# Attention: two GpSimd pieces of a weight split move from slot 8 of a group to slots 1 and 2 of the next

### Which function is being tuned?

```python
x = x + jnp.tanh(g_xattn[0]) * _L0_xattn_ref(_layernorm(x), ctx_1024, ctx_1024, ...)   # x: (4, 1024, 256), ctx: (4, 77, 256), 16 heads
x = x + jnp.tanh(g_ffn[0])   * _L0_ffn_ref(_layernorm(x), ...)                         # ternary weights
x = x + jnp.tanh(g_xattn[1]) * _L1_xattn_ref(_layernorm(x), ctx_1024, ctx_1024, ...)
x = x + jnp.tanh(g_ffn[1])   * _L1_ffn_ref(_layernorm(x), ...)                         # 8 experts, W1[e]: (1024, 256), W2[e]: (256, 1024)

# attention, per head
attn = jax.nn.softmax(jnp.einsum('bhqd,bhkd->bhqk', q, k) * SCALE, axis=-1)
x = jnp.einsum('bhqk,bhkd->bhqd', attn, v)
```

### What was edited?

GpSimd still makes pieces 0 and 1 of a block behind slot 6 of the same group. Pieces 2 and 3 no longer come behind slot 8, but behind slots 1 and 2 of the next group. The high halves on ScalarE stay where they were.

```diff
-    "pool": {"c": 4, "rsqrt": 4, "bias": 5, "x": 7, "late": {6: (0, 1), 8: (2, 3)}, "lo": (0, 1, 2, 3, 5, 7, 9)},
+    "pool": {"c": 4, "rsqrt": 4, "bias": 5, "x": 7, "late": {6: (0, 1)}, "behind": {1: 2, 2: 3}, "lo": (0, 1, 2, 3, 5, 7, 9)},
...
                     if i < NG - 1:
                         for q in at["late"].get(n, ()):
                             late_lo(gi, q)
+                    if i and n in at["behind"]:
+                        late_lo(gi - 1, at["behind"][n])
```

### What does the profiler show before the change?

One profiled execution on the slowest core, in us unless ns is written; L12 is line 12 of the kernel. 1 busy time (PEld: TensorE's weight loads), 2 busy tenths in 40 slices (PEclk: granted clock), 3 DMA queues, 4 the chain that ended last, 5 costly groups with the idle time before them and its releaser, 6 DMA issues.

```text
span 1219.0 us, 28513 instructions
## 1 busy us (share of the span) xinstructions
PE 1037.0 (85%) x9427; PEld 744.9 (61%) x9428; DVE 858.9 (70%) x1982; ACT 600.1 (49%) x1107; POOL 665.9 (55%) x614
## 2 busy tenths in 40 slices
PE   6778888767888876788888664699999999999997
PEld 3345555444445442455555454588888888888886
DVE  4877888786888559678887678466666666666664
ACT  1456666546999972566665561232332233223321
POOL 4257777766778553577778500244454445444544
PEclk9789999998999986999999865799999999999999
DMA  9011111104112100111111285222232223223231
GB/s 312 4 36 36 36 36 35 57 19 141 55 56 64 36 35 1 35 53 53 54 53 53 70 268 186 71 43 41 45 52 39 46 47 52 40 44 52 43 43 19
DMA packets 55965, 74.99 MB, mean 62 GB/s; under 512 B 11154, under 2 KB 44308, under 8 KB 55764
## 3 DMA queue, kind: packets, MB, share of 16 engines
q1 hardware_dynamic: 40724, 54.52, 13.8%
q0 software_dynamic: 15168, 19.50, 9.9%
HBM read 48.69 MB, written 27.13 MB: 62 GB/s over the span
## 4 chain that ended last, share of the span: by engine, by line
PE 54%; DVE 20%; ACT 11%; POOL 7%; issue 5%; DMA 2%; SPq 1%; POOLq 0%; ACTq 0%; DVEq 0%
PE ps L806 17%; PE ps L820 16%; DVE WE L1166 5%; ACT WE L985 2%; PE ps L511 2%; ACT WE L971 2%; POOL WE L1668 2%; ACT WE L979 2%; DVE area L1240 2%; DVE WE L1149 2%; PE ps L579 2%; POOL area L1699 1%; PE ps L794 1%; PE ps L562 1%; PE ps L565 1%
## 5 line engine op out<-in xcount | busy, mean ns | idle before, releaser
L1056 ACT ACTIVATE X<-ps,b1t 128x256 f32<-128x256 f32 x312 | 130.8, 470 | 329.3 <-PE ps L806 329.3
L1821 POOL DMA_INDIRECT out<-area x78 | 124.7, 1598 | 207.4 <-issue 188.3
L806 PE MATMUL ps<-area,WE 128*128 128x256 f16 x1872 | 215.9, 276 | 5.6 <-DVE area L1552 3.4
L820 PE MATMUL ps<-WE,X 128*128 x1872 | 210.6, 273 | 0.0
L806 PEld LDWEIGHTS ps<-area,WE 128*128 x1872 | 183.2, 99 | 35.1 <-issue 11.0
L820 PEld LDWEIGHTS ps<-WE,X 128*128 128x128 f16 x1872 | 181.6, 98 | 20.3
L1699 POOL TENSOR_TENSOR area<-WE,area 128x512 f16<-128x512 f32 (+1 forms) x112 | 134.3, 1202 | 91.9 <-ACT WE L886 90.3
L883 ACT ACTIVATE area<-ps 128x512 f16<-128x512 f32 (+1 forms) x160 | 96.0, 600 | 108.4 <-PE ps L565 107.8
L1813 POOL DMA_INDIRECT area<-rows,area x82 | 83.2, 1015 | 89.3 <-DVE area L1541 55.1
L1166 DVE TENSOR_REDUCE WE<-ps 128x8 bf16<-128x616 f32 x128 | 101.2, 796 | 37.4 <-PE ps L511 36.8
L579 PEld LDWEIGHTS ps<-WE,area 128*128 128x128 f16 (+1 forms) x1920 | 67.9, 97 | 72.3 <-DVE area L1240 26.1
(11 more groups left out here) (227 smaller groups left out, 1966.9 us busy)
## 6 DMA issues: line engine op xcount, KB each, us to landing
area<-ew SPq DMA_DIRECT2D x24, 512.0 KB, 3.9
WE<-late SPq DMA_DIRECT2D x16, 512.0 KB, 7.2
WE<-ew SPq DMA_DIRECT2D x8, 512.0 KB, 5.3
late<-WE SPq DMA_DIRECT2D x8, 512.0 KB, 3.0
late<-area SPq DMA_DIRECT2D x8, 512.0 KB, 2.8
out<-X SPq DMA_DIRECT2D x8, 512.0 KB, 4.5
rows<-area SPq DMA_DIRECT2D x8, 512.0 KB, 4.1
X<-x SPq DMA_DIRECT2D x3, 1024.0 KB, 12.3
```

What stands on the lines that cost most here:

```text
L806: last = T.matmul(ps[:, H1 + q, (m % 2) * ST:(m % 2 + 1) * ST], lw, xsT[:, par, w, c, :], start=n == 0, stop=n == 5)
L820: last = T.matmul(ps[:, YB2[s_], 0:D], hid[:, par, w, m * ST + s_ * P:m * ST + (s_ + 1) * P], rw, start=n == 0, stop=n == 3 * MC - 1)
L1056: last = A.activation(gel[:, q, v * ST:(v + 1) * ST], ps[:, 1 + q, v * ST:(v + 1) * ST], ACT.Gelu, bias=b1t[:, bass.ds(e * MC + 2 * q + v, ...
L1821: G.indirect_dma_start(out, bass.IndirectOffsetOnAxis(ap=scatter_now[:, par, s_:s_ + 1], axis=0), yb[:, par, s_, :], None, bounds_check=B ...
```

### How fast was the old version?

| | before |
|---|---|
| time, median of 3 runs | 1218.04 us (1215.13 to 1220.72) |
| profiled execution's own time | 1221.26 us |
| its span | 1219.0 us |
| busy: TensorE matmuls | 1037.0 us (85%) |
| busy: VectorE | 858.9 us (70%) |
| busy: ScalarE | 600.1 us (49%) |
| busy: GpSimd | 665.9 us (55%) |
| mean granted TensorE clock | 0.935 of full speed |

### Did it help?

The edit saved 0.94% of the run time.

The changed kernel took 1208.48 us in the median (1203.77 to 1208.94, 4 runs) beside 1219.38 us for the kernel before on the same chip (4 runs): ratio 0.9906, 95% interval 0.9883 to 0.993, which is 8.5 to 14.3 us less.

A forecast was written before the change was run, and what follows sets the result against it. The prediction took TensorE to set the attention groups' pace, stopped where operands come late. A gain of 11 us less 2 us given back made 9 us, so 1209 us, between 1203 and 1215.

The forecast's parts named there:

- The main cause: Repeating attention groups: pieces ahead of slot 9's low half on GpSimd leave TensorE idle 0.92 us; moving them ends this.
- Only the wait is won, not the pieces' time: At slot 9, the 0.92 us wait goes, not the whole 1.75 us moved; TensorE itself then holds.
- Twelve groups with 0.92 us each, 11 us: Six groups in each layer lose TensorE's wait for slot 9's low half; the gain carries over: 11 us.
- the 16.1 us of waits that the prediction read: TensorE's waits of this kind over both layers in the kernel before: 15 times, 16.1 us.
- Layer 0 gives back 0.4 us in five groups: Layer 0, ahead of slot 2: a 0.8 us piece overruns by about 0.4 us in five groups, 2 us given back.
- The step that was seen: Layer 0: VectorE's weight rounding stretches GpSimd's work at slots 1 and 2, so a piece there overruns by about 0.4 us.
- The way to the other side: Pieces ahead of slots 2 and 3 delay the maxima: 14 groups lose 1.75 us, gain 0.92; 13 us slower, 1231; slower: 0.05.

### Why was the prediction right, with two terms mis-sized?

**The main cause is shown.** A slot's low half is a subtraction on GpSimd or VectorE that TensorE needs before it multiplies with the values. In the kernel before, GpSimd made two weight pieces (1.75 us) between the low half of the next normalised input and the low half of slot 9, and TensorE stood idle 0.92 us for the latter in the repeating groups. The change takes the pieces out of that place. In layer 1 the group goes from 26.39 to 25.47 us, by 0.92. With the pieces kept at the end of their group and only put behind slot 9's low half, the group took 25.47 us in both layers, and the kernel 1208.35 us beside 1219.31 before: the order in GpSimd's list is what counts. The repeating groups don't owe it to TensorE's clock: in layer 1's from the second group on, the granted clock was full (1.00, 2.4 GHz) in both kernels.

**Only the wait is won, not the pieces' time: right.** The prediction took 0.92 us a group of the 1.75 that moved, as behind the wait TensorE's own work holds. With one piece left in its place the group took 25.77 us in layer 1: the first piece was worth 0.62 us, the second 0.30, as in a queue where only the overrun counts.

**Twelve groups with 0.92 us each, 11 us: the sum is near, its parts are not.** Of the 16.1 us of waits that the prediction read, ten waits stand at slot 9 of groups 1 to 5 (counted from 0) of the two layers: nine of 0.92 to 0.93 us and one of 1.91, 10.2 us in all. The changed kernel has none in these places. In layer 1 these five groups became 0.91 to 0.93 us shorter each, as predicted. The first group, counted too, shows no such wait. In layer 0 GpSimd held nothing up there (the low half ends at 79.56 us, TensorE takes it at 81.22). In layer 1 the low half came just as late (it ends at 512.84), but TensorE's score matmuls filled the time, as its granted clock was 0.50 of full speed (1.2 GHz) from 510.1 to 513.5 us. The rows are of the kernel before; such a matmul takes 0.63 us there and 0.38 at full speed:

```profile
511.69 1.15 POOL L1699 TENSOR_TENSOR area<-WE,area 104x512 f16<-104x512 f32 x1
...
512.41 0.63 PE L565 MATMUL ps<-WE,indt 128*128 128x512 bf16 x1
512.90 0.70 PE L579 MATMUL ps<-WE,area 104*128 104x51 f16 x12
```

This group became 1.14 us shorter at the full clock of the changed kernel. How much of it the pieces gave stays open: with both pieces behind slot 1, and so none ahead of slot 9, but at the lower clock once more, it took 26.03 us, beside 25.92 before.

**Layer 0 gives back 0.4 us in five groups: mis-sized, and half understood.** It is 0.59 us in a repeating group, some 3 us in all. The step that was seen holds: the rounding on VectorE stretches the piece ahead of slot 2 from 0.67 to 1.65 us, and TensorE gets to slot 2 0.30 us later. The step left out is contention further on: GpSimd's list now falls otherwise, VectorE's low half of slot 6 takes 0.98 us instead of 0.68, and TensorE gets to slot 8 another 0.27 us later. With both pieces behind slot 1 only the first of these was there, with 0.92 us at slot 2, and layer 0's group took 26.40 us.

**The last two groups of a layer were not in the sum.** They have no next input to normalise, but in group 6 the pieces stood ahead of low halves too. TensorE's waits for these went in layer 0 from 1.16 and 1.68 us to 0.63 and 0.55, in layer 1 from 2.21 to 1.17. In layer 1's last group two waits are new, 0.37 and 0.61 us, for the low halves of slots 2 and 3, behind the pieces' new places. From the first slot of a group to the first of the next, the last two groups of both layers became 2.3 us shorter together.

**The time is right in part by luck.** Measured in the same way, the twelve groups that were counted became 9.1 us shorter, where 9 was forecast: 5.7 in layer 1 and 3.3 in layer 0. In layer 0 the larger give-back, and 0.6 us that its first group lost as the lower clock fell on more of its score matmuls, were made up by group 1. Its wait was 1.91 us and not 0.92, the clock was 0.50 of full speed for 3.4 us behind it, and without both this group became 2.5 us shorter. With the last two groups it is 11.4 us, beside a difference of medians of 10.9 us with an interval of 8.5 to 14.3. The forecast was 9 us less than 1218.04, so 1209; measured were 1219.38 us before and 1208.48 after.

**The way to the other side did not come about, but was nearer than it looked.** It was that the pieces ahead of slots 2 and 3 delay the maxima of the next group by their whole length, for 1231 us. The repeating groups of layer 1 showed no wait for slots 2 and 3, because GpSimd's idle 1.39 us took the pieces; 0.29 us of it was left. With the pieces behind slots 2 and 3 instead, the group took 26.41 us in both layers and the kernel 1215.52 us. The wait for slot 9 had gone all the same; VectorE's normalisation took 2.17 us instead of 1.51 and slot 6's low half 1.00 instead of 0.68, 0.98 us together, since GpSimd's later work fell on them, and TensorE then waited for the maxima.

### What carries over to other kernels?

Where an engine's list puts work with slack ahead of an operand that another engine waits for, the gain of moving it was here the wait that the other engine shows, and not the length of what is moved. The new place needs as much care: look for idle time in front of an operand there, and at which VectorE operations GpSimd's later work will overlap. One slot further along, the same pieces cost 0.94 us a group more, all that had been won there.

### What did the runs show of the hardware?

GpSimd and VectorE held each other up more than had been expected, in both directions. A GpSimd piece of 0.67 us took 1.65 where it began 0.41 us after a VectorE operation of 1.53 us. A VectorE subtraction of 128x512 elements took 2.13 us where it began 0.54 us after a GpSimd operation of 2.13. In these rows the operation that began first kept its length, and the other ended 0.53 to 0.55 us after it. A small shift decides which of the two waits. In the changed kernel the subtraction for slot 6 begins 0.03 us ahead of a piece in layer 1, takes 0.68 us, and the piece takes 1.18; in layer 0 it begins 0.25 us behind the first of two pieces and takes 0.98 (each piece is shown alone):

```profile
573.73 0.68 DVE L1240 TENSOR_TENSOR area<-WE,area 128x512 f16<-128x512 f32 x1
573.76 1.18 POOL L1722 TENSOR_TENSOR area<-area 128x256 f16<-128x256 f32 x1
...
205.20 0.67 POOL L1722 TENSOR_TENSOR WE<-WE 128x256 f16<-128x256 f32 x1
205.45 0.98 DVE L1240 TENSOR_TENSOR area<-WE,area 128x512 f16<-128x512 f32 x1
```

Four normalisations took 2.17 us instead of 1.51, all of it in the first (1.20 instead of 0.54), and eight took 10.15 instead of 7.22. The Trainium skill says in "GPSIMD Engine Reference", section "Key points", that GpSimd shares its SBUF interfaces with VectorE and contends with VectorE instructions that run in a two-port mode or have two SBUF inputs. The traces agree as far as they go: the subtraction (0.98 instead of 0.68 us) has two such inputs. In which mode the normalisation (2.17 instead of 1.51) and the operation of 1.53 us ran, no row here tells.
